# Products of zeros in TensorE's early waits, two transfers in other queues, early sums and minima

## The edit

`keep_warm(n)` multiplies n times a 128x128 and a 128x256 float32 piece of a mask buffer that holds zeros, into a PSUM bank that has no other use at these places. Ten such products stand ahead of the first pass, four in pass -2 and eleven in pass -1. The rows of biases (512 KB) go from ACT's queue into SP's, behind the mask; the last piece of the first context load (64 KB) goes from SP's queue into ACT's. On DVE, the sums of squares of the first context keys stand ahead of the low half of `wo`, and in pass 0 two minima stand ahead of the work for the next batch.

```diff
@@ -231,11 +231,14 @@
                 sp.dma_start(c_in[p][:, :, 0:DC], c_t[:, t, :]).then_inc(batch_in[p], 16)
                 sp.dma_start(c_in[p][:, :, DC:DC + DH], c_t[:, t, P:DC]).then_inc(batch_in[p], 16)
 
-            load(0)
+            sp.dma_start(x_all[:, 0:TT, :], x_t[:, 0:TT, :]).then_inc(batch_in[0], 16)
+            sp.dma_start(c_in[0][:, :, 0:DC], c_t[:, 0:TT, :]).then_inc(batch_in[0], 16)
             sp.dma_start(wlat_raw, w_lat.rearrange("(k p) n -> p k n", p=P)).then_inc(wlat_in, 16)
             sp.dma_start(wctx_raw, w_ctx.rearrange("(k p) n -> p k n", p=P)).then_inc(wctx_in, 16)
             load(1)
             sp.dma_start(mask_all[:, :], mask.rearrange("(o b) n -> o (b n)", o=1).broadcast_to([P, B * N])).then_inc(mask_in, 16)
+            sp.dma_start(row_b[:, :, :], rows.rearrange("(o r) d -> o r d", o=1).broadcast_to([P, 4, D])
+                         ).then_inc(rows_in, 16)
             sp.dma_start(wo_raw, w_o.rearrange("(k p) n -> p k n", p=P)).then_inc(wo_in, 16)
             sp.dma_start(w1_raw, w1.rearrange("(k p) n -> p k n", p=P)).then_inc(w1_in, 16)
             sp.dma_start(w2_raw, w2.rearrange("(k p) n -> p k n", p=P)).then_inc(w2_in, 16)
@@ -480,14 +483,25 @@
                     outputs(g, m, each=not more and m == HT - 1)
 
 
+            def keep_warm(n):
+
+                for _ in range(n):
+                    pe.matmul(o_bank[:, 0:N], maskb[0][:, 0:P], maskb[0][:, 0:N], start=True, stop=True)
+
             def step(t):
                 lat_transposes(t + 2)
                 prob_transposes(t, 0)
+                if t == -1:
+                    keep_warm(3)
                 q_transposes(t + 1)
                 if t == 1:
                     pe.wait_ge(wo_lo_s, 1)
                 out_projection(t - 1, kind_bank["y"])
                 ctx_transposes(t + 2)
+                if t == -2:
+                    keep_warm(4)
+                if t == -1:
+                    keep_warm(4)
                 k_transposes(t + 1, 0)
                 k_transposes(t + 1, 1)
                 prob_transposes(t, 1)
@@ -521,7 +537,11 @@
                 project_v(t + 2)
                 scores(t + 1, 6)
 
+            pe.wait_ge(setup_p, 2)
             pe.wait_ge(vecs_in, 16)
+            keep_warm(5)
+            pe.wait_ge(mv_ready, 1)
+            keep_warm(5)
             for t in range(-2, B):
                 step(t)
             hidden(0, 1)
@@ -688,14 +708,18 @@
 
             def step(t):
                 probT_even(t - 1, 4)
+                if t == 0:
+                    mask_and_min(0, 2)
+                    mask_and_min(0, 3)
                 ctx_high(t + 1)
                 if t == -1:
                     dve.wait_ge(wctx_hi_s, 1)
                     dve.tensor_sub(wctx_lo[:, :, :], wctx_raw, wctx_hi[:, :, :].bitcast(F32)).then_inc(wctx_lo_s, 1)
                 moments(t + 2)
                 probT_even(t - 1, 6)
-                mask_and_min(t, 2)
-                mask_and_min(t, 3)
+                if t != 0:
+                    mask_and_min(t, 2)
+                    mask_and_min(t, 3)
                 square_sums_lat(t + 1)
                 normalise(t + 2)
                 if t == -2:
@@ -706,6 +730,8 @@
                 mask_and_min(t, 5)
                 oT_low(t - 1)
                 if t == -1:
+                    square_sums_ctx(0)
+                if t == -1:
                     dve.wait_ge(wo_hi_s, 1)
                     dve.tensor_sub(wo_lo[:, :, :], wo_raw, wo_hi[:, :, :].bitcast(F32)).then_inc(wo_lo_s, 1)
                     dve.wait_ge(rows_in, 16)
@@ -714,7 +740,8 @@
                     mask_bias(0)
                 scale_lat(t + 1)
                 inverse_sums(t, 2)
-                square_sums_ctx(t + 1)
+                if t != -1:
+                    square_sums_ctx(t + 1)
                 mask_and_min(t, 6)
                 mask_and_min(t, 7)
                 if t == B - 1:
@@ -916,8 +943,7 @@
         @block.scalar
         def _(act):
             act.dma_start(vecs_sb[:, :], vecs).then_inc(vecs_in, 16)
-            act.dma_start(row_b[:, :, :], rows.rearrange("(o r) d -> o r d", o=1).broadcast_to([P, 4, D])
-                          ).then_inc(rows_in, 16)
+            act.dma_start(c_in[0][:, :, DC:DC + DH], c_t[:, 0:TT, P:DC]).then_inc(batch_in[0], 16)
 
             @of_batch
             def lnT_out(f):
```

## The computation

```python
def attention(ctx, latents, mask):             # 16 batches, 4 heads of 64
    xn, ln = layernorm(ctx), layernorm(latents)     # (256, 192), (256, 256)
    q = ln @ Wq.T
    k, v = split(concat([xn @ Wkv.T, ln @ Wlkv.T]))  # 512 keys
    qn, kn = rmsnorm(q) * 64 ** -0.5, rmsnorm(k)
    attn = softmax(where(mask, qn @ kn.T, -big))
    return (attn @ v) @ Wo.T + bo
x = x + attention(ctx, layernorm(x), mask)
x = x + light_ffn(layernorm(x)) + selected * heavy_ffn(layernorm(x))
...
```

## The kernel as it stood

| what | value |
|---|---|
| time, median of 3 runs | 625.81 us (625.16 to 626.24) |
| the profiled execution's own time | 625.26 us |
| its span | 623.4 us |
| PE busy | 573.9 us (92%) |
| DVE busy | 488.7 us (78%) |
| ACT busy | 379.8 us (61%) |
| POOL busy | 341.6 us (55%) |

### Profiler output for the unedited kernel

The page is one execution under the profiler, slowest core; times in us unless marked ns, Lnnn a source line. Parts: engine busy times, 40 slices in busy tenths (PEclk is TensorE's granted clock), DMA queues, the critical chain, the costliest instruction groups (busy, mean ns, idle before and its releaser), DMA issues.

```text
span 623.4 us, 11279 instructions
## 1 busy us (share of the span) xinstructions
PE 573.9 (92%) x3828; PEld 467.2 (75%) x3828; DVE 488.7 (78%) x1301; ACT 379.8 (61%) x804; POOL 341.6 (55%) x373
## 2 busy tenths in 40 slices
PE   1778989899999999999999998799999999999997
PEld 1656767677677677778777776589898898999986
DVE  3664889899999899999999987768989757455454
ACT  3447687677677677767767765636544445544452
POOL 1657698898898889889888875430101101011000
PEclk9978999999999999999999999999999999999999
DMA  9501101101101101101100000000000021010010
GB/s 303 156 3 33 35 1 35 34 1 35 35 2 36 35 0 35 35 1 35 35 2 2 1 1 1 1 1 1 1 1 1 1 101 35 1 34 0 34 36 34
DMA packets 20032, 18.26 MB, mean 29 GB/s; under 512 B 5136, under 2 KB 18960, under 8 KB 19984
## 3 DMA queue, kind: packets, MB, share of 16 engines
q1 hardware_dynamic: 19696, 17.04, 8.6%
q10 hardware_dynamic: 288, 0.60, 0.3%
HBM read 13.45 MB, written 4.19 MB: 28 GB/s over the span
## 4 chain that ended last, share of the span: by engine, by line
PE 55%; POOL 19%; DVE 18%; ACT 3%; issue 3%; DMA 1%; SPq 0%; DVEq 0%; ACTq 0%; POOLq 0%
PE bank L440 16%; PE bank L424 16%; PE bank L264 10%; POOL rr L1156 8%; POOL prob L1169 6%; DVE prob L623 5%; PE bank L372 4%; PE bank L387 3%; DVE probT L630 2%; DVE ss L593 2%; POOL kc L1162 2%; PE bank L349 2%; DVE st L557 1%; POOL ss L1154 1%; PE bank L413 1%
## 5 line engine op out<-in xcount | busy, mean ns | idle before, releaser
L1169 POOL TENSOR_SCALAR prob<-prob,rden 128x512 f32<-128x512 f32 x128 | 107.5, 852 | 12.9 <-DVE rden L636 12.9
L992 ACT ACTIVATE prob<-prob,mn 128x512 f32<-128x512 f32 x128 | 93.1, 730 | 22.4 <-DVE mn L623 22.4
L1076 ACT ACTIVATE prob<-bank,vecs_sb 128x512 f32<-128x512 f32 x72 | 49.6, 689 | 89.6 <-PE bank L424 89.0
L623 DVE CUSTOM_DVE_ANT_0 prob<-bank,maskb 128x512 f32<-128x512 f32 x128 | 84.0, 684 | 22.8 <-PE bank L264 22.5
L1228 POOL TENSOR_TENSOR x_all<-x_all,row_b 128x1024 f32 x8 | 19.4, 2428 | 142.4 <-DVE qk L739 142.4
L755 DVE TENSOR_TENSOR h_lo<-prob,h_hi 128x512 fp32r<-128x512 f32 x72 | 56.7, 788 | 49.3 <-ACT h_hi L1081 48.2
L440 PE MATMUL bank<-w_hi,h_hi 128*128 128x256 f32 x288 | 82.9, 288 | 0.5 <-ACT h_hi L1081 0.5
L440 PE MATMUL bank<-w_hi,h_lo 128*128 128x256 f32 x288 | 81.5, 283 | 0.0
L440 PE MATMUL bank<-w_lo,h_hi 128*128 128x256 f32 x288 | 81.3, 282 | 0.0
L372 PE MATMUL bank<-vecs_sb,prob 128*128 128x128 f32 x512 | 71.7, 276 | 9.1 <-POOL prob L1169 5.6
L1156 POOL TENSOR_TENSOR rr<-ss,neg_half 128x16 f32<-128x16 f32 (+1 forms) x32 | 74.1, 2314 | 2.7
(11 more groups left out here) (156 smaller groups left out, 1487.4 us busy)
## 6 DMA issues: line engine op xcount, KB each, us to landing
x_all<-in_x SPq DMA_DIRECT2D x16, 256.0 KB, 2.8
out<-x_all SPq DMA_DIRECT2D x7, 512.0 KB, 3.0
c_in<-in_ctx_in SPq DMA_DIRECT2D x16, 192.0 KB, 2.9
x_all<-in_w SPq DMA_DIRECT2D x2, 1152.0 KB, 11.4
c_in<-in_ctx_in SPq DMA_DIRECT2D x16, 64.0 KB, 3.0
sq<-in_w_lat SPq DMA_DIRECT2D x1, 768.0 KB, 7.2
row_b<-in_rows ACTq DMA_DIRECT2D x1, 512.0 KB, 6.0
prob<-in_w_ctx SPq DMA_DIRECT2D x1, 512.0 KB, 8.0
```

The source lines that it names most:

```text
L623: dve.tensor_tensor_reduce(prob[:, u, :], s_bank[u % 2][:, :], maskb[t % 2][:, :], 1.0, BIG, ALU.add, ALU.min, mn[:, u:u + 1]).then_inc(s_ ...
L992: act.activation(prob[:, u, :], prob[:, u, :], ACT.Exp, bias=mn[:, u:u + 1], scale=-1.0, accum_out=den[:, u:u + 1]).then_inc(e_done, 1)
L1076: act.activation(h_raw[m % 3], bank[4 + m % 3][:, :], ACT.Gelu, bias=vh[:, 4 + m:5 + m]).then_inc(gelu_done, 1)
L1169: pool.tensor_scalar(prob[:, u, :], prob[:, u, :], rden[:, u:u + 1], 1.0, ALU.mult, ALU.mult).then_inc(p_ready, 1)
```

## On the chip

Change in run time: -0.81%.

The changed kernel takes 620.35 us, the median of 4 runs (619.72 to 621.14), where the kernel before took 625.48 us beside it (4 runs, 624.54 to 626.24). The ratio is 0.9919, with a 95% interval from 0.9898 to 0.994: 0.8%, or 5.1 us, faster. The profiled execution took 619.72 us, its span is 617.9 us.

The account below looks back on a forecast made before the run. PE's waits for short chains and its half-speed products in the first three passes were taken to set the end; gains of 1.7, 2.5, 1.2, 1.4 and 1.0 make 7.8 us, less one for late zeros: 619.0 us, from 615.0 to 623.5.

Parts of the forecast that it names:

- The fifth step: Later in the early passes: ten context products 2 us shorter, DVE (minima delay 0.6 us) and ACT then limit, counted 1.0 us.
- the first twelve projections shrink by 2.5 us: Twelve projections behind the first load: 5.47 us before, 2.9 us at full clock, 2.5 less.
- the sum: Gains over the first three passes, together 7.8 us, less a microsecond for zeros that end late.
- the first load lands 1.7 us earlier: First load: without 512 KB of rows beside it and with its last piece in another queue, 1.7 us earlier.
- late zeros take 1.0 us of it: Before the first transposes: zeros that end late, a microsecond taken off the gain.
- the first key transposes come 1.2 us earlier: Wait before the first keys: moved context sums bring 1.9 us, four zero products overrun by 0.7, leaving 1.2.
- the key transposes and the next projections gain 1.4 us: Key transposes and the projections after them: 1.4 us gained at full clock.
- every later pass shifts by the gain: Passes behind the early ones: every later pass shifts by the early gain, 7.8 us before the late zeros are taken off.
- The strongest way to the other side: Zeros don't raise the clock, cost 0.9 us each, fours overrun 2 us waits by 1.5 each: 628 us; slower: 0.05.

## Afterwards

### Why the prediction was right in the main and 1.35 us too fast

The main cause is TensorE's clock: with products of zeros in PE's early waits, the products of 512 columns behind them follow each other every 0.23 us instead of 0.43. With all zeros taken out, and the transfers and the DVE order left as changed, the kernel took 624.29 us beside 624.08 of the kernel before: no gain. With the zeros alone it took 620.67 us beside 624.08, which is 3.7 us of the 5.1 by the ratio. The transfers alone are worth 1.9 us by theirs. The predicted time, 619.0 us, lies 1.35 us below the measured 620.35; the gain was put at 6.8 us and is 5.1. Step by step, by the traces, with the start of a set of latent transposes (one set for each batch) as the mark. The fifth step below is the one that failed; in the kernel before, its stretch begins with this row of DVE, the first minimum of pass 0, and ends with this row of PE, the third set:

```profile
37.95 0.69 DVE L623 CUSTOM_DVE_ANT_0 prob<-bank,maskb 128x512 f32<-128x512 f32 x1 [1.50 <-PE bank L264]
```

```profile
51.89 0.66 PE L275 MATMUL bank<-vecs_sb,ln 128*128 128x128 f32 x4
```

- That the zeros hold the clock, so that the first twelve projections shrink by 2.5 us: right. From the first start to the start of the product behind them they took 5.26 us and take 2.90, 2.4 less; without the zeros they take 5.26 again. (The 2.5 set 5.47, which runs to the end of the last one, against starts alone.) The transposes ahead of them were faster too, which the sum left out: from the first set to the projections it was 4.14 us and is 3.67.
- That the first load lands 1.7 us earlier and late zeros take 1.0 us of it: too careful on both counts. The load landed 2.57 us earlier, and the zeros ended 0.3 us late in this trace. In the trace with the minima put back, whose start is the same, they ended 1.3 us later still, since they ran slow for longer: twelve of their instructions took 3.75 us there, against 2.65 in another trace of that start. So the price of the ten products ahead of the first transposes isn't fixed.
- That the first key transposes come 1.2 us earlier, by 1.9 from the moved sums less 0.7 for zeros that overrun the wait: the sums gained 0.67 us, and nothing was overrun; PE still waited 0.41 us behind the four products. The step counted POOL's scaling of the sums at its old 0.37 us. Moved up, it falls beside DVE's scaling of the queries and takes 1.55 us.
- That the key transposes and the next projections gain 1.4 us: 1.0. From the key transposes to the first scores it was 3.82 us and is 2.82. At full clock the projections must wait for POOL's low half, which ends at 28.91 us, just ahead of their start at 28.97.
- That the stretch behind it gains 1.0 us at full clock, with a delay of 0.6 us for the moved minima inside: this is the step that failed. From the first minimum of pass 0 to the third set of latent transposes the kernel before took 13.94 us and the changed one takes 13.92 (31.56 to 45.48). With the minima alone put back it takes 12.06. Against that first trace 1.9 us were to be had, and the minima took all of it. In a second execution of the kernel before, profiled later, the stretch took 12.59 us (39.29 to 51.88), so that part of the gain counted here belonged to that one trace. With the moved minima DVE waits 0.98 us for their scores, the next batch's halves and moments come late, POOL's roots with them, and DVE, ACT and PE in turn wait for those. PE idles 2.13 us, the transposes behind that run at half speed (granted clock 0.68 from 44 to 48 us), and the next pass takes 25.00 us instead of 23.77. Those are 3.1 us in the trace. That this wait alone makes the clock fall isn't shown: without the zeros PE idles 2.13 us at the same place too, and the transposes behind it take 0.63 us, full speed. In times, the moved sums and minima together cost 2.6 us where there were no zeros (624.29 against 621.71 us); with the zeros the intervals are too wide to show it.
- That every later pass shifts by the gain: right. From the fourth set to the end the changed kernel takes 547.4 us and all its variants 547.2 to 547.4. In the first profile of the kernel before that stretch was 546.2 us, but 548.9 in its second, where the clock fell once more in the feed-forward stage (0.91 from 400 to 420 us).

By the terms, the changed trace is 6.7 us ahead of the first trace of before at the fourth set, where the sum has 6.8. That is luck: the load and the late zeros came out 1.5 us better than counted, the keys, the projections behind them and the stretch of the minima 2.0 us worse, and the pass behind it 0.3 better. Against the second trace of before it is 5.2 us, since the clock fell at different places in the two. A sum taken from one trace carried more than a microsecond of this one execution.

The strongest way to the other side, zeros that leave the clock low and cost 0.9 us each, didn't happen: four products took 1.89 us. (By its own prices, with all three groups of four 1.5 us too long, it ends at 628.6 us and not at 628.)

Two things aren't settled. One is how much the time would gain with the minima back: the trace says 3.1 us less what late zeros take, the ratios (0.9917 with the minima back, 0.9919 with them moved up) say nothing either way. The other is the size of the whole gain. The changed kernel ran beside four executions of the kernel before with a median of 625.48 us; later, on two chips, the kernel before took 624.08 us (21 executions) and 623.45 (11). Of these 32, 24 have a mean granted clock of 0.991 and took 622.5 to 624.6 us, and the five at 0.985 took 626.0 to 626.9; both profiles of it lie near the lower clock (0.986 and 0.985). The changed kernel wasn't run again beside them, so up to 2 of the 5.1 us may be which executions stood beside it.

### What to carry to other kernels

Where PE waits for short chains and then runs at half clock, products without use in the waits can be worth more than shortening the chains: here the earlier load alone gained 1.9 us, the earlier load with the moved operations nothing, and the products of zeros alone 3.7 us. Put them where the wait is longer than they are at full clock, and look at what the next wait does when PE comes earlier. Moving an operation up in one engine's program helps only if its input is there: a minimum that waits 1 us for its scores holds back everything behind it, on three other engines too. Before a sum is taken from a trace with a falling clock, a second execution is worth its time.

### What the runs showed of the hardware that was not expected

A GpSimd instruction of 8 columns took 1.55 us instead of 0.37 beside a VectorE product of two SBUF operands: it began at 23.26 us, DVE's ended at 24.44, and 0.37 us behind that is 24.81, where it ended. It looks as if it stood still for as long as DVE's ran. The Trainium skill, "SBUF — State Buffer", in "Who interferes with whom", says that a DVE instruction with two SBUF inputs contends with a GpSimd instruction that reads SBUF, since its second input comes through a shared read interface, and calls the shared ports an exclusive lock. The three traces with the moved sums (1.55 us in each) and the five with the old order (0.37) agree with it.

The granted clock of a stretch can't be trusted at the start. For the kernel before it reads 1.00 from 16 to 20 us, where products of 512 columns follow each other every 0.43 us, as slowly as at a recorded 0.50 later:

```profile
16.00:20.00 4.00, 3.40 (x8) 2.75 (x9) 3.45 (x7) 0.92 (x3) 3.41 (x3) 1.00 1.09 352
```

The distance between products tells the clock where the record doesn't.
